# Writing out a cross-attention stage and moving its layer norm's apply from VectorE to ScalarE

### What does this kernel compute?

```python
def _layernorm(x, axis=-1, eps=1e-05):
    m = jnp.mean(x, axis=axis, keepdims=True)
    v = jnp.var(x, axis=axis, keepdims=True)
    return (x - m) / jnp.sqrt(v + eps)

def _L0_xattn_ref(x1, x2, x2_mask, W, diagonal):
    x1_rep = jax.nn.relu(jnp.einsum('bld,hd->blh', x1, W))
    x2_rep = jax.nn.relu(jnp.einsum('bld,hd->blh', x2, W))
    scores = jnp.einsum('bih,bjh->bij', x1_rep * diagonal, x2_rep)
    m = (1.0 - x2_mask.astype(scores.dtype)) * NEG
    alpha = jax.nn.softmax(scores + m[:, None, :], axis=-1)
    return jnp.einsum('bij,bjd->bid', alpha, x2)

x = x + jnp.tanh(g_xattn[0]) * _L0_xattn_ref(_layernorm(x), ctx_1024, mask, W, diagonal)
...
```

### What does the change do?

`over_pairs` is called with every pair written out, so that the first stage has no loop. The helpers `norm_*` are replaced by `lean_*`: the mean and the variance come from VectorE's aggregate instruction (`bn_aggr`), VectorE adds epsilon and makes the negated mean, and GpSimd multiplies it by the reciprocal deviation. The apply leaves VectorE's list, where it stood between the maxima and the residual; it becomes four ScalarE activations between the exponentials of g and the relu of g+1.

```diff
 def over_pairs(eng, pairs, prepare, work, peeled=1):
     prepare(0)
     for p in range(peeled):
         work(p, p + 1)
-    with eng.Fori(peeled, pairs - 1) as p:
-        work(p, p + 1)
+    if peeled < pairs - 1:
+        with eng.Fori(peeled, pairs - 1) as p:
+            work(p, p + 1)
     work(pairs - 1, None)
...
-            ln = norm_tiles(st, "lnA")
+            ln = lean_tiles(st, "lnA")
...
-            lnA = norm_sems("a_ln")
+            lnA = lean_sems("a_ln")
...
-                over_pairs(eng, PAIRS, prepare, work, peeled=2)
+                over_pairs(eng, PAIRS, prepare, work, peeled=PAIRS - 1)
...
# SyncE
-                    over_pairs(sp, PAIRS, prepare, work, peeled=2)
+                    over_pairs(sp, PAIRS, prepare, work, peeled=PAIRS - 1)
...
# GpSimd
-                        norm_pool(pool, g, slot, ln, lnA)
+                        lean_pool(pool, g, slot, ln, lnA)
...
# ScalarE
+                    def apply(g, slot):
+                        if later(g, 2):
+                            act.wait_ge(xT_done, g - 1)
+                        lean_apply(act, g, slot, lambda b: X[:, g * GB + b, :], lambda b: xn[:, slot, b, :], ln, lnA)
+
                     def first(g, p, slot):
                         mask_copy(g, p, slot)
+                        apply(g, slot)
                         copies(g, slot)
...
                         exps(g, slot)
+                        if nxt2 is not None:
+                            apply(nxt2, slot)
                         if nxt is not None:
                             relu(nxt, 1 - slot)
...
# VectorE
                     def moments(g, p, slot):
                         v.wait_ge(x_loaded[slot], 16 * (p + 1))
-                        norm_moments(v, g, slot, lambda b: x_of(g, b), ln, lnA)
-
-                    def apply(g, slot):
-                        if later(g, 2):
-                            v.wait_ge(xT_done, g - 1)
-                        norm_apply(v, g, slot, lambda b: x_of(g, b), lambda b: xn[:, slot, b, :], ln, lnA)
+                        lean_moments(v, g, slot, lambda b: x_of(g, b), ln, lnA)
 
                     def first(g, p, slot):
                         moments(g, p, slot)
-                        apply(g, slot)
...
                         maxima(g, slot)
-                        if nxt2 is not None:
-                            apply(nxt2, slot)
                         if prv is not None:
                             residual(prv, 1 - slot)
```

### Where does the old version spend its time?

The page is one execution under the profiler, slowest core; times in us unless marked ns, Lnnn a source line. Parts: engine busy times, 40 slices in busy tenths (PEclk is TensorE's granted clock), DMA queues, the critical chain, the costliest instruction groups (busy, mean ns, idle before and its releaser), DMA issues.

```text
span 1163.1 us, 23011 instructions
## 1 busy us (share of the span) xinstructions
PE 987.0 (85%) x6234; PEld 742.9 (64%) x6273; DVE 937.9 (81%) x3077; ACT 787.8 (68%) x1702; POOL 595.0 (51%) x686
## 2 busy tenths in 40 slices
PE   4886798888669999943799999999999969999997
PEld 3665576767447888831566666666666747777675
DVE  4996798888747888857889889988998758888885
ACT  3664777766447777722477777777678668788876
POOL 2221477777724444446578888888885340111110
PEclk9998799999979999975799999999999989999999
DMA  3446422222468888822122122211221000000000
GB/s 108 133 127 142 135 86 89 84 88 87 134 200 263 280 281 279 280 68 36 32 39 38 35 35 40 38 34 35 38 38 16 1 1 14 25 18 18 19 26 28
DMA packets 129706, 100.79 MB, mean 87 GB/s; under 512 B 64600, under 2 KB 107392, under 8 KB 129616
## 3 DMA queue, kind: packets, MB, share of 16 engines
q1 hardware_dynamic: 115664, 57.31, 18.5%
q0 software_dynamic: 13952, 42.42, 12.6%
HBM read 43.57 MB, written 30.56 MB: 64 GB/s over the span
## 4 chain that ended last, share of the span: by engine, by line
PE 18%; DVE 13%; issue 9%; POOL 8%; ACT 7%; ACTq 0%; DMA 0%; DVEq 0%; POOLq 0%
POOL c_yr L2556 3%; POOL c_ln_rstd L312 3%; PE c_bA L2174 2%; DVE c_ln_stats L295 2%; PE c_psS L2271 2%; PE c_psS L2273 2%; PE c_psS L2272 2%; DVE c_mx L2732 2%; PE c_psS L2092 2%; PE c_psO L2118 2%; ACT c_yr L278 1%; POOL c_yr L2564 1%; PE c_bB L2143 1%; ACT c_n L321 1%; DVE c_sc L2740 1%
## 5 line engine op out<-in xcount | busy, mean ns | idle before, releaser
L2556 POOL DMA_INDIRECT c_yr<-routed_out,homes x128 | 134.4, 1050 | 40.8 <-issue 38.4
L1417 POOL DMA_INDIRECT routed_rows<-b_xnw,b_slots x128 | 125.5, 981 | 47.5 <-issue 36.1
L321 ACT ACTIVATE c_n<-c_y,c_ln_shift,c_ln_rstd 128x128 f32<-128x128 f32 x192 | 79.1, 488 | 35.4 <-POOL c_ln_shift L314 35.3
L1444 POOL TENSOR_TENSOR b_hl<-b_hf,b_hh 128x512 fp32r<-128x512 f32 x40 | 51.6, 1290 | 88.2 <-ACT b_hh L1349 88.2
L312 POOL TENSOR_TENSOR c_ln_rstd<-c_ln_vareps,half_neg 128x4 f32<-128x4 f32 x64 | 67.3, 1051 | 47.6 <-DVE c_ln_vareps L305 47.0
L2271 PE MATMUL c_psS<-d_wkh,d_xl 128*128 128x512 f32 x192 | 87.8, 457 | 4.3 <-DVE d_xl L2947 3.7
L267 POOL TENSOR_TENSOR lnD_vareps<-lnD_var,eps_tile 128x4 f32<-128x4 f32 x16 | 5.9, 369 | 150.3 <-DVE lnD_var L257 150.3
L2272 PE MATMUL c_psS<-d_wkl,d_xh 128*128 128x512 f32 x192 | 75.8, 395 | 0.0
L2273 PE MATMUL c_psS<-d_wkh,d_xh 128*128 128x512 f32 x192 | 75.7, 394 | 0.0
L2492 ACT ACTIVATE c_kbd<-c_kbd,d_big,d_hsc 128x512 f32<-128x512 f32 x64 | 51.9, 811 | 26.5 <-DVE d_hsc L2959 26.5
L2174 PE MATMUL c_bA<-c_l2T,c_hT 128*128 128x128 f32 x512 | 62.2, 275 | 3.8 <-issue 2.4
(11 more groups left out here) (399 smaller groups left out, 3272.7 us busy)
## 6 DMA issues: line engine op xcount, KB each, us to landing
b_wc<-b_we POOLq DMA_DIRECT2D x40, 624.0 KB, 4.0
b_xnw<-routed_rows SPq DMA_DIRECT2D x40, 258.0 KB, 4.0
routed_out<-b_yw SPq DMA_DIRECT2D x40, 256.0 KB, 2.6
X<-in_x SPq DMA_DIRECT2D x16, 256.0 KB, 3.0
out_x<-X SPq DMA_DIRECT2D x16, 256.0 KB, 2.3
ctxs<-in_ctx SPq DMA_DIRECT2D x16, 154.0 KB
mski<-in_mask_BxS_if SPq DMA_DIRECT2D x16, 154.0 KB, 4.1
ctxv<-in_ctx SPq DMA_DIRECT2D x16, 154.0 KB
```

What stands on the lines that cost most here:

```text
L321: i = act.activation(dst(b), src(b), ACT.Identity, bias=shift_t[:, slot, b:b + 1], scale=rstd_t[:, slot, b:b + 1])
L1417: pool.indirect_dma_start(out=xs, out_offset=bass.IndirectOffsetOnAxis(ap=slots[:, c, g * GB + b:g * GB + b + 1], axis=0), in_=xnw[:, g % ...
L2556: pool.indirect_dma_start(out=yr[:, g % 2, c, b, :], out_offset=None, in_=ys, in_offset=bass.IndirectOffsetOnAxis(ap=homes[:, c, g * GB + ...
```

### What were the times without the change?

| what | value |
|---|---|
| time, median of 3 runs (lowest to highest) | 1165.83 us (1164.79 to 1169.44) |
| the profiled execution: its own time, its span | 1164.77 us, 1163.1 us |
| busy over the span: PE, DVE, ACT, POOL | 85%, 81%, 68%, 51% |
| busy from 20 to 104 us (84 us): PE, DVE, ACT, POOL | 72.30, 75.89, 52.88, 16.87 us |
| granted TensorE clock from 20 to 104 us | 1.00 of full speed |
| start of the scores' matmuls of three successive groups | 58.90, 64.48, 70.14 us |

### What was predicted before the run?

The prediction took a closed loop through ScalarE's apply to bound the first stage: 6.56 us a group against 5.6, +0.95 over about 12 groups, +11.4 us, so 1177 us, range 1169 to 1184.

### Did it help?

Slower: a run takes 0.97% more time than it did.

The changed kernel takes 1179.23 us (median of 4 runs, 1174.15 to 1179.72); the kernel before, run beside it, 1165.31 us (1164.02 to 1169.44). The ratio is 1.0097, with a 95% interval of 1.0060 to 1.0133. The profiled execution took 1179.04 us, its span is 1177.4 us: 14.3 us longer than before.

The account below looks back on a forecast made before the run.

Parts of the forecast that it names:

- The main cause: First stage: ScalarE's apply behind the exponentials, with transposes ahead of the next scores, closes a loop of 6.56 us a group.
- Freeing VectorE: First stage: VectorE sets the pace, busy 75.89 of 84 us; the change takes 1.11 us of apply a group off it.
- The moments' changed form: First stage: the small steps of the moments change form, counted as even.
- The other way that it named: First stage: the loop stays open, TensorE paces at 4.8 us, 12 groups give back 9 us: 1157 us; faster by over 0.5%: 0.08.
- The price of the apply on ScalarE: First stage: the apply's term in the loop, 1.65 us a group on ScalarE.
- The sum for a group: First stage: the loop's durations add to 6.56 us against 5.6, so +0.95 us a group.
- From the first transposes to the next scores: TensorE in the first stage: at most 1.53 us, of which 1.3 was taken, because VectorE's late relu held the scores.
- The scores I took at their duration: TensorE in the first stage: the scores' term in the loop, 1.09 us a group.
- the semaphore behind them: First stage loop: one of two semaphores, given 0.12 us together.
- about twelve: First stage: groups that pay the added +0.95 us, making +11.4 us.
- the last two slow groups: End of the first stage: two slow groups hide in TensorE's 4.13 us of idle time before the attention awaiting `ctxv`.

### Why was the prediction right on the cause, and where its sum was off?

The prediction was 1177 us, in a range of 1169 to 1184, slower with a chance of 0.81. Measured: 1179.23 us, 1.0097 times the kernel before (1.0060 to 1.0133). It had the cause right; that its sum came so near is in part luck, as two of its terms were off in opposite ways.

**The main cause.** The change put the apply, which ran on VectorE beside the exponentials, behind the exponentials on ScalarE. TensorE's list has the transposes of that apply's result ahead of the next scores. So scores, maxima, exponentials, apply and transposes of one group, and the scores of the next, stand in one line: 1.05 + 1.02 + 1.38 + 1.68 + 1.20 = 6.33 us by the trace, and the groups came 6.34 us apart where they had been 5.62 apart. Over twelve groups this makes 8.8 of the 13.9 us. With the apply alone put back on VectorE the pace was 5.53 us and the time 1165.56 us, that of before. With the apply moved ahead of the exponentials, the same instructions gave 5.61 us a group and 1171.12 us. With the relu of the next group's projection, 0.47 us, moved ahead of the apply and so into the chain, they gave 6.82 us a group and 1183.06 us. With only the loop written out the kernel took 1166.89 us, against 1165.72 for the kernel before.

The order of the lists is what makes this binding. The Trainium skill, "PSUM — Partial Sum Buffer", section "Engine vs sequencer instructions", says that the queues of ScalarE, VectorE and GpSimdE are strict first in, first out, and that TensorE's matmuls start and complete in program order. The trace agrees: TensorE stood idle 1.66 us in front of the transposes, in the group from 60.84 to 67.17 us, with the probabilities of group g, ready since 64.4, to be transposed behind them in its list.

**Freeing VectorE would not help.** The prediction held that VectorE set the pace and that taking the apply off it would still lose time. Right: VectorE went from 75.89 to 56.08 busy us of 84, and the kernel became slower. That VectorE set the pace before was read from its busy time, and no run tried it by itself. The moments' changed form was counted as even, and it was, nearly: with it, and the apply on VectorE, the pace was 5.53 us a group, against 5.59 with the loop written out alone.

**The other way that it named.** If the chain did not close, the pace would fall to the 4.8 us a group that TensorE was busy, and the time to 1157 us. The apply ahead of the exponentials took the transposes' wait away (1.0 us in all from 40 to 100 us, against 16.8), but the pace stayed at 5.61 us a group, in steps of 6.10 and 5.12 in turn. So 4.8 was not to be had in this way.

**The price of the apply on ScalarE.** Taken as 1.65 us from a later stage's apply of the same shape; it measured 1.63. The Trainium skill, "ScalarE: Activation LUTs", section "What ACT_TABLE_LOAD costs", gives 186 ns + 0.833 ns a column, 93 ns for each pointer operand, and an overlap of 93 ns back to back. An estimate from it for 128 columns with two pointer operands is 479 ns for one and 1.64 us for four, and the trace agrees: 478 ns mean for one, 1.63 us for four.

**The sum for a group was too high.** Predicted 6.56 us, or +0.95; measured 6.33, or +0.73 from the pace of 5.62. From the first transposes to the next scores I took 1.30 us; it was 1.20. The scores I took at their duration, 1.09 us, with 0.06 for the semaphore behind them; from their start to the masking's start was 1.05, in the changed kernel's trace. These two terms make 0.20 of the 0.23 us.

**The first groups cost more than the sum gave them.** The sum had one price for all groups and counted about twelve, without two that hide at the end. Twelve groups at +0.73 give 8.8 us, where it had 11.4. But the stage had lost 4.53 us by its third group, 0.90 of it before the first scores. TensorE had stood idle 2.80 us in front of the first transposes of the chain, at 26.50 us. Then its granted clock fell, to a mean of 0.61 from 26 to 33 us, that is, to its lower level of 1.2 GHz for most of that time, and in it the scores of the group at 27.88 us took 1.83 us instead of 1.01. The kernel before had 1.00 throughout there. This loss doesn't go with the closed chain alone: with the apply ahead of the exponentials the third group's scores were still 4.09 us later than before, with a mean clock of 0.55 in the same 7 us. With the apply on VectorE they were 0.41 us earlier than before, with 1.00. How much of the loss is the lower clock and how much the waiting, no run divides.

**What hides at the end.** The prediction let the last two slow groups, 1.9 us, hide behind the late load of `ctxv`, the context that the last attentions read. Right, roughly: the loads of the expert weights, ahead of it in SyncE's queue, were issued from 101.39 us instead of 89.54, which is 11.85 later, and the next stage started 11.45 us later. The difference fell from 13.32 us at the scores of group 14 to 11.45 us at the start of the next stage, and the wait for the load from 4.13 to 2.57 us. So 4.53 + 8.8 - 1.9 = 11.4 us, which is the predicted sum of the stage, but by two errors that cancel: the price of a steady group was too high, that of the first groups too low.

**The last 2.6 us were not forecast.** In the profiled execution the last stage was longer by that much, with a granted clock of 0.84 instead of 1.00 in 22 us near its start. The kernel with the apply back on VectorE had the same 0.84 and the same long last stage at the time of the kernel before, and the one with the relu moved, the slowest of all, had 1.00 and 204.8 us. So it comes without the apply's move. There is one trace of each kernel, and executions differ: 25 of the kernel before took from 1161.14 us, at a mean granted clock of 0.954, to 1172.81 us, at 0.940. The trace of the kernel before has 0.954, that of the changed kernel 0.945. So the 2.6 us can't be put down to the change; what brings the slow start stays open.

### What carries over to other kernels?

Before moving an operation to an idler engine, follow its result once round the loop: what stands ahead of it in the new engine's list, and what stands behind its consumer in the consumer's list. If both belong to the same group's chain, parallel work turns into series. The busy shares of the kernel before didn't show this; the order of the lists did. In the trace afterwards it shows as rows that each begin where the last one ended, with every engine idle in turn. The cure to try first is the place in the list: the swap of two lines gave back 8.1 of 13.5 us here. It didn't make the move pay: the kernel stayed 5.4 us over before, while leaving the apply on VectorE cost nothing.

### What did the runs show of the hardware that I had not expected?

TensorE's clock fell at the start of the chain: after 2.80 us of idle time the granted clock had a mean of 0.61 for 7 us, while in the steady chain, with 1.66 us of idle time in each group of 6.34 us, it stayed at 1.00. The length of a single gap doesn't sort these cases: with the apply ahead of the exponentials the gap at that place was 1.98 us and the clock fell to a mean of 0.55, and with the relu ahead of the apply there was a gap of 2.15 us in each steady group and it stayed at 1.00. A written-out stage of 16 groups on five engines ran at the pace of the loop, 5.59 against 5.62 us a group.
